# Second attention's scores on VectorE: eight multiply-and-sum calls for each group of heads, or one product and one sum

## The chip, the cores and the metric

The kernel runs on one core of one Trainium2 chip. The metric is the device time of one execution in microseconds (us); below, a time "before" is that of the kernel without the change. A core has five engines that run their own instruction streams and wait for each other by semaphores: PE (TensorE, matrix products, with PEld for its weight loads), DVE (VectorE), ACT (ScalarE), POOL (GpSimd) and SP (which here only issues transfers).

## What is computed

One decoder layer in f32 on x of 4 batches x 512 tokens x 256 channels: a linear attention, a second attention with a short window, and a mixture of 64 experts (8 for each token) with shared experts, each followed by a residual sum and a layer norm. The change lies in the scores of the second attention. Cut to that, the reference is:

```
def _L0_xattn_ref(q, kv, seg_id, ...):
    kv_c = kv @ w_kv_comp
    qc = q @ w_q_down
    q_nope = (qc @ w_q_up).reshape(b, lq, H, HD)
    q_rope = _rope((qc @ w_q_rope).reshape(b, lq, H, R), ...)
    k_nope = (kv_c @ w_k_up).reshape(b, lk, H, HD)
    k_rope = _rope(kv_c @ w_k_rope, ...)
    scale = 1.0 / np.sqrt(HD + R)
    scores = (einsum('bqhd,bkhd->bhqk', q_nope, k_nope) + einsum('bqhr,bkr->bhqk', q_rope, k_rope)) * scale
    good = (k_idx <= q_seg) & (k_idx >= q_seg - LOOKBACK)
    attn = softmax(where(good, scores, neg))
    ...
x = _layernorm(x + _L0_xattn_ref(x, ctx_1024, itok_BxS_0_511, ...))
```

With LOOKBACK = 2 each query sees three keys at most. The kernel gathers for each query its own three key rows (64 latent and 64 rotary channels), takes the differences of two of them to the third (`dj`: two keys x 128 channels for each query), and needs for 16 heads x 2 keys the sum over 128 channels of query times key difference, times the scale.

## The kernel before

A batch of 512 tokens is worked as four tiles of 128 tokens (partitions). The first 500 us treat the four batches in a software pipeline, `body(c, a, b)`: in one pass the second attention and the router of batch b, the first attention of batch a = b + 1, and the input products of batch c = b + 2 are interleaved in an order that is written out by hand on each engine. The last batch's second half is a body of its own, `alone`. After that a loop over the experts' blocks (`wgu`, `wd`, gathers of `expert_rows`, scattered sums into `acc`) takes the rest; the change doesn't touch it.

The scores of one tile come in four groups of four heads. For a group PE makes one product `queries` (L646, L658): 128 tokens x 512 columns (4 heads x 128 channels) into one PSUM bank; the four groups go to banks X0 to X3 (bank4 to bank7), and for the first half of the last batch to S1, S2 and S3 in turn (`queries_ahead`, L668). DVE reads the bank in `scores` (L1304): for each of 4 heads and 2 keys one call of tensor_tensor_reduce, which multiplies 128 columns of the bank with 128 columns of `dj`, scales and sums them into one column of `sc`, so eight calls for a group. In the instruction stream each call is two instructions, the product with its running sum and the reading of the accumulator (both L1314). The products themselves go to a tile that nobody reads (`junk`, the bytes of `p1`; in `alone` for two groups `cl`). The eighth call of a group raises the semaphore `dv_ttr`. PE waits for `dv_ttr` before it writes a bank again, and in `scored` (L671) before the input products of batch c take the banks.

In a pass the order on DVE is: the two late groups of tile 0, `gated` (L1260), tile 1, `features` (L1265), tile 2, `key_values` (L1272, L1273), tile 3, then `maximum` (L1325 on: masks are added to the scores in L1331, the maximum over the three keys is subtracted), `attend` (L1277), `softmax` (L1340 to L1342, `at`), `weigh` (L1349, `p1`), `latents` (L1357, `cl`). The two early groups of tile 0 are done at the end of the pass before (`early(scores, 0, EARLY)`), ahead of the last `shared_down` (L1446). The exponential between `maximum` and `softmax` is ACT's (L1056); on ACT's queue it stands behind the gate of batch c (L1005), which waits for PE's input product L570 and through it for the load of `xT` on SP's queue (L360). POOL's part of the weighing (L1786, `p2`) waits for `at`; on POOL's queue it stands behind `dispatch` (L1795), 32 indirect transfers that write the rows of the batch before to the experts' lists. In the last batch the scores of tiles 0 and 1 are done group by group between the router and shared experts of the batch before (`scores_ahead`, L1320), and tiles 2 and 3 in `alone` (L1482 on).

```
for g in groups:
    dve.wait_ge(sm["pe_Q"], n(b, 16, t * 4 + g + 1))
    dve.wait_ge(sm["dv_ttr"], n(b, 16, max(t * 4 + g - 1, 0)))
    for h in range(HG):
        for j in range(2):
            last = v.tensor_tensor_reduce(out=..., in0=..., in1=dj[:, t, j, :], scale=..., accum_out=...)
    last.then_inc(sm["dv_ttr"], 1)
```

Of the kernel before, what the change touches and what calls it, by code (L numbers as in the profile page):

```python
# [36 lines left out]
P = 128  # L37
# [33 lines left out]
def decoder_layer(nc, a_in):  # L71
    ctx = ExitStack()
    with ctx:
# [5 lines left out]
        def sem(name):  # L79
            return ctx.enter_context(nc.semaphore(name))  # L80

        def dram(name, shape, dt=F32):
# [190 lines left out]

        ld_w0, ld_bg, ld_wc, ld_w1, ld_w2, ld_in, st_fill, st_pad, st_blk, ld_tab, w_ld, ld_x, gath, disp, disp2 = (
            sem(s) for s in ("ld_w0", "ld_bg", "ld_wc", "ld_w1", "ld_w2", "ld_in", "st_fill", "st_pad", "st_blk", "ld_tab", "w_ld", "ld_x", "gath", "disp", "disp2"))
        COUNTED = ("pe_set pe_kcat pe_in pe_qT pe_kv pe_den pe_on pe_y pe_x1T pe_qc pe_Q pe_cT pe_o pe_x2T "
                   "pe_lg pe_sgu pe_shT pe_sd pe_rk pe_cnt pe_base "
                   "ac_set ac_k ac_g ac_e ac_qT ac_v ac_mean ac_den ac_rec ac_n ac_x1T ac_qc ac_x1 ac_ex ac_cT ac_x2T ac_el ac_st "
                   "ac_shT ac_own "
                   "dv_set dv_z dv_f dv_bd dv_rec dv_oT dv_mv1 dv_x1p dv_x1 dv_ttr dv_L dv_A dv_p1 dv_c dv_x2p dv_mv2 dv_x2 "  # L280
                   "dv_parts dv_sel dv_stg dv_slot dv_sh dv_acc dv_end "
# [50 lines left out]
        def quads_of(eng):  # L332

            eng.wait_ge(ld_tab, 32)
            return eng.value_load(quads_dram[0:1, 0:1], min_val=1, max_val=NBLK_MAX // UB)
# [14 lines left out]
        def _(sp):  # L350
# [104 lines left out]
            sp.wait_ge(sm["dv_end"], 2 + CREDIT)  # L455
            sp.dma_start(blk_dram.rearrange("(h p) v -> p h v", p=P), tabi[:]).then_inc(st_blk, 16)
            sp.dma_start(quads_dram, qi[0:1, 0:1]).then_inc(st_blk, 16)
            sp.dma_start(ring_dram, ringi[:]).then_inc(st_blk, 16)
            sp.wait_ge(st_blk, 48)
            step_table = tabs[:].rearrange("o (q v) -> o q v", v=QW)  # L460
# [739 lines left out]
        def _(dve):  # L1200
# [103 lines left out]
            def scores(b, t, groups=range(H2 // HG), weighed=0, use=None, out=junk):  # L1304
                if t == 0:
                    dve.wait_ge(sm["po_D"], n(b, 1, 1))
                if t == weighed:
                    dve.wait_ge(sm["dv_c"], n(b, NT, weighed))
                for g in groups:
                    dve.wait_ge(sm["pe_Q"], n(b, 16, t * 4 + g + 1))  # L1310
                    dve.wait_ge(sm["dv_ttr"], n(b, 16, max(t * 4 + g - 1, 0)))
                    for h in range(HG):
                        for j in range(2):
                            last = v.tensor_tensor_reduce(  # L1314
                                out=out[:, g % 2, 2 * h + j, :], in0=(use or (X0, X1, X2, X3)[g])[:, h * KD:(h + 1) * KD], in1=dj[:, t, j, :],
                                scale=float(HD + ROPE) ** -0.5, scalar=0.0, op0=ALU.mult, op1=ALU.add,
                                accum_out=sc[:, t, j + 1, g * HG + h:g * HG + h + 1])
                    last.then_inc(sm["dv_ttr"], 1)

# [5 lines left out]
            def maximum(b, ts=ALL):  # L1325
                dve.wait_ge(sm["po_mask"], n(b, 1, 1))
                dve.wait_ge(sm["dv_ttr"], n(b, 16, 4 * ts.stop))
                mb = [msk[:, j, ts].unsqueeze(2).broadcast_to([P, size(ts), H2]) for j in range(WIN)]
                v.tensor_copy(lg3[:, ts, 0, :], mb[0])
                for j in (1, 2):  # L1330
                    last = v.tensor_tensor(lg3[:, ts, j, :], sc[:, ts, j, :], mb[j], ALU.add)  # L1331
                link(last)
# [149 lines left out]
            def alone(b):  # L1482
# [5 lines left out]
                scores(b, 2, range(0, 2), out=cl[:].rearrange("p s (i k) -> p s i k", k=KD))  # L1488
                dve.wait_ge(sm["dv_ttr"], n(b, 16, 10))
                for t in tiles(FIRST):  # L1490
# [448 lines left out]
```

## Time and profile before

| what | value |
|---|---|
| time before, median of 3 runs | 975.1 us (973.03 to 976.65) |
| the profiled execution's own time | 978.03 us |
| its span in the profile | 976.2 us |
| busy: PE, PEld | 819.1 us (84%), 573.9 us (59%) |
| busy: DVE, ACT, POOL | 519.8 us (53%), 296.3 us (30%), 535.8 us (55%) |
| instructions on DVE | 2625 |
| chain that ended last | PE 50%, DVE 17%, issue 14%, POOL 8%, DMA 5% |

The times are device microseconds of the core. A profile belongs to one execution, here 0.3% above the median of the runs; the span is the part of it between the first and the last instruction. Busy shares are means over stages with different limits, so what a change in one stage is worth is read from the rows of that stage. In the trace's order of time a row has its start, its duration, the engine, the line of the kernel, the operation, the tiles that it writes and reads, and in brackets how long its engine had been idle before it and what released it. Durations of DVE instructions overlap: the distance from one start to the next is what an instruction costs in a row of them.

### The profile page before, as it was taken

What the parts mean: (1) busy time and instruction counts of PE and PEld (TensorE: products, weight loads), DVE (VectorE), ACT (ScalarE), POOL (GpSimd) and SP (SyncE); (2) the same over time, 40 slices, a digit from 0 to 9 for tenths busy, and PEclk for the clock granted to TensorE, in tenths of its full rate; (3) what the DMA queues carried; (4) which work ended last, traced back from release to release, by engine and by line L of the source; (5) the groups of instructions that cost most, each with busy time, mean ns of one, the idle gap of its engine ahead of it and who ended that gap; (6) DMA issues with size and microseconds to landing.
All of it is one profiled execution on the core that took longest, in us unless ns stands there. A gap on an engine that the chain in (4) does not pass through costs nothing.

```text
span 976.2 us, 16912 instructions
## 1 busy us (share of the span) xinstructions
PE 819.1 (84%) x3643; PEld 573.9 (59%) x3644; DVE 519.8 (53%) x2625; ACT 296.3 (30%) x763; POOL 535.8 (55%) x512
## 2 busy tenths in 40 slices
PE   5869789897989498577659999999999998999940
PEld 2544456555755475355437777777677775777730
DVE  2255775797579848965713343343334342434326
ACT  2332132213321211011124444444344442444413
POOL 1430086377737763853735666666466654565644
PEclk9979898998999699877779999999899998999985
DMA  8659712240313126720346789988789897688767
GB/s 240 159 158 270 243 33 76 75 159 34 101 45 140 54 66 248 244 95 27 131 128 110 139 187 214 222 195 201 178 181 209 179 196 174 131 181 172 119 155 251
DMA packets 109648, 149.38 MB, mean 153 GB/s; under 512 B 14304, under 2 KB 89033, under 8 KB 109417
## 3 DMA queue, kind: packets, MB, share of 16 engines
q1 hardware_dynamic: 78025, 102.36, 36.3%
q0 software_dynamic: 31008, 46.09, 24.4%
q10 hardware_dynamic: 576, 0.52, 0.2%
q8 instruction: 11, 0.18, 0.1%
q14 instruction: 28, 0.23, 0.1%
HBM read 83.94 MB, written 64.99 MB: 153 GB/s over the span
## 4 chain that ended last, share of the span: by engine, by line
PE 50%; DVE 17%; issue 14%; POOL 8%; DMA 5%; SPq 4%; ACT 1%; ACTq 0%; DVEq 0%; POOLq 0%
PE bank L900 16%; PE bank L920 13%; POOL expert_rows L1795 5%; PE bank L688 4%; DVE p L1314 3%; DMA xg<-expert_rows 3%; PE bank L893 3%; PE bank L913 3%; PE bank L570 3%; PE bank L679 2%; DVE cl L1357 1%; PE bank L629 1%; DVE g L1390 1%; DMA fc<-acc 1%; PE bank L705 1%
## 5 line engine op out<-in xcount | busy, mean ns | idle before, releaser
L1845 POOL DMA_INDIRECT acc<-ye,tw x164 | 255.8, 1560 | 184.6 <-ACT ye L1176 119.5
L900 PE MATMUL bank<-wgu,xgT 128*128 x672 | 216.4, 466 | 0.0
L1795 POOL DMA_INDIRECT expert_rows<-stg,slot x128 | 125.7, 982 | 96.6 <-DVE slot L1434 57.9
L920 PE MATMUL bank<-wd,hT 88*128 x656 | 158.5, 385 | 0.0
L900 PEld LDWEIGHTS bank<-wgu,xgT 128*128 128x128 f32 x672 | 123.3, 194 | 55.1 <-issue 3.0
L920 PEld LDWEIGHTS bank<-wd,hT 88*128 88x128 f32 x656 | 120.0, 193 | 13.7
L1625 DVE TENSOR_TENSOR hh<-sg,bank 128x176 f32<-128x176 f32 x166 | 56.0, 337 | 131.0 <-ACT sg L1169 131.0
L1630 DVE COPY hT<-bank 88x256 f32<-88x256 f32 x166 | 62.6, 415 | 106.1 <-PE bank L913 106.0
L1314 DVE CUSTOM_DVE_ANT_0 p<-bank,dj 128x128 f32<-128x128 f32 x496 | 106.4, 285 | 10.4 <-PE bank L658 10.3
L1169 ACT ACTIVATE sg<-bank 128x176 f32<-128x176 f32 x166 | 52.6, 317 | 170.5 <-PE bank L900 170.5
L1176 ACT ACTIVATE ye<-bank,tw 128x256 f32<-128x256 f32 x164 | 77.4, 473 | 72.2 <-PE bank L920 37.2
L570 PE MATMUL bank<-wcat,xT 128*128 128x512 f32 x128 | 63.9, 635 | 12.4 <-ACT wkc L975 6.4
L1786 POOL TENSOR_TENSOR p<-at,dj 128x1024 f32<-128x1024 f32 x16 | 36.1, 2269 | 65.7 <-DVE at L1342 58.2
L893 PE MATMUL bank<-ident,xg 128*128 128x128 f32 x336 | 53.4, 278 | 18.2 <-DMA xg<-expert_rows 18.0
L893 PEld LDWEIGHTS bank<-ident,xg 128*128 128x128 f32 x336 | 41.7, 142 | 43.7 <-DMA xg<-expert_rows 23.2
L688 PE MATMUL bank<-wo,cT 128*128 128x256 f32 x256 | 60.6, 391 | 2.7 <-issue 1.4
L1164 ACT ACTIVATE xgT<-bank 128x256 f32<-128x256 f32 x168 | 56.1, 381 | 17.2 <-PE bank L893 17.1
L658 PE MATMUL bank<-mabs,qcT 96*128 96x512 f32 x112 | 54.9, 616 | 5.1 <-DVE ac L1446 2.8
L688 PEld LDWEIGHTS bank<-wo,cT 128*128 128x128 f32 x256 | 49.1, 197 | 11.0 <-issue 3.0
L679 PE MATMUL bank<-ident,cl 128*128 128x128 f32 x128 | 22.9, 338 | 35.8 <-DVE cl L1357 34.3
L913 PE MATMUL bank<-ident,hh 128*88 128x128 f32 x332 | 51.1, 275 | 0.1
L570 PEld LDWEIGHTS bank<-wcat,xT 128*128 128x128 f32 x128 | 24.5, 206 | 41.9 <-issue 39.4
(247 smaller groups left out, 1076.1 us busy)
## 6 DMA issues: line engine op xcount, KB each, us to landing
xg<-expert_rows SPq DMA_DIRECT2D x170, 160.5 KB, 2.4
wgu<-in_wgu SPq DMA_DIRECT2D x48, 352.0 KB
expert_rows<-pad SPq DMA_DIRECT2D x1, 10272.0 KB, 44.5
wd<-in_wd SPq DMA_DIRECT2D x48, 176.0 KB
wgu<-in_wgu SPq DMA_DIRECT2D x1, 5632.0 KB
acc<-zero SPq DMA_DIRECT2D x2, 2048.0 KB, 34.6
key_table<-kcs SPq DMA_DIRECT2D x12, 256.0 KB
wd<-in_wd SPq DMA_DIRECT2D x1, 2816.0 KB
```

The source lines that it names most:

```text
L570: last = mm(bk[:, :], xT[:, k, t * P:(t + 1) * P], wcat[:, k, w0:w0 + 2 * C], start=(k == 0), stop=(bk is ab and k == KC - 1))
L688: mm(use[3][:, 0:C], cT[t % 2][:, i, :], wo2[:, i, :], start=(i == 0), stop=False)
L893: last = tr(bank[2 + u % 2][:, k * P:(k + 1) * P], xg[u][:, k * P:(k + 1) * P], ident[:])
L900: last = mm(bank[u % 2][:, 0:2 * I_R], xgT[u][:, k, :], wgu[:, place[u], k, :].rearrange("p o i -> p (o i)"), start=(k == 0), stop=(k == K ...
L913: last = tr(bank[4 + u % 2][0:IH, i * P:(i + 1) * P], hh[u % 2][:, i * IH:(i + 1) * IH], ident[:])
L920: last = mm(bank[6 + u % 2][:, 0:C], hT[u % 2][:, i, :], wd[:, place[u], i, :].rearrange("p o c -> p (o c)"), start=(i == 0), stop=(i == 1))
L1164: f(xgT[u][:], bank[2 + u % 2][:, 0:C].rearrange("p (k t) -> p k t", k=KC), ACT.Copy).then_inc(me["ac_xT"][u], 1)
L1176: f(ye[u][:], bank[6 + u % 2][:, 0:C], ACT.Copy, scale=tw[u][:, 1:2]).then_inc(me["ac_y"][u], 1)
L1314: last = v.tensor_tensor_reduce(out=out[:, g % 2, 2 * h + j, :], in0=(use or (X0, X1, X2, X3)[g])[:, h * KD:(h + 1) * KD], in1=dj[:, t, j, :],
L1630: v.tensor_copy(hT[u % 2][:], bank[4 + u % 2][0:IH, 0:2 * P].rearrange("p (i t) -> p i t", i=2)).then_inc(me["dv_hT"][u], 1)
L1795: g.indirect_dma_start(rows, bass.IndirectOffsetOnAxis(ap=slot[:, t, i:i + 1], axis=0), stg[:, t, :], None).then_inc(disp if t < NT // 2 e ...
L1845: g.indirect_dma_start(acc_all, bass.IndirectOffsetOnAxis(ap=tw[u][:, 0:1].bitcast(I32), axis=0), ye[u][:], None, compute_op=ALU.add).then ...
```

## The change

In `scores` the eight calls of a group become one tensor_tensor of 4 heads x 2 keys x 128 channels (1024 columns; the bank's columns are read once for each key, the key differences once for each head) and one tensor_reduce that sums 128 columns eight times. The product raises `dv_ttr`, so PE's waits now mean that the bank has been read; a new semaphore `dv_red` is raised by the sum. A product waits until the sum before last is done (it uses the same half of the scratch tile), a sum waits for its product. Products and sums are staggered: with several groups in a call, the sum of a group is issued behind the product of the next. The scale moves from the scores to `maximum`, whose addition of the mask becomes a scalar_tensor_tensor of the same size. To free a semaphore for `dv_red`, `st_blk` is dropped and `ld_tab` counts its three transfers as well.

```diff
             def quads_of(eng):
-            eng.wait_ge(ld_tab, 32)
+            eng.wait_ge(ld_tab, 48 + 32)
...
-            sp.dma_start(blk_dram.rearrange("(h p) v -> p h v", p=P), tabi[:]).then_inc(st_blk, 16)
-            sp.dma_start(quads_dram, qi[0:1, 0:1]).then_inc(st_blk, 16)
-            sp.dma_start(ring_dram, ringi[:]).then_inc(st_blk, 16)
-            sp.wait_ge(st_blk, 48)
+            sp.dma_start(blk_dram.rearrange("(h p) v -> p h v", p=P), tabi[:]).then_inc(ld_tab, 16)
+            sp.dma_start(quads_dram, qi[0:1, 0:1]).then_inc(ld_tab, 16)
+            sp.dma_start(ring_dram, ringi[:]).then_inc(ld_tab, 16)
+            sp.wait_ge(ld_tab, 48)
...
-                for g in groups:
+                def summed(g):
+
+                    dve.wait_ge(sm["dv_ttr"], n(b, 16, t * 4 + g + 1))
+                    v.tensor_reduce(sc[:, t, 1:WIN, g * HG:(g + 1) * HG].rearrange("p j h -> p h j"),
+                                    out[:, g % 2].rearrange("p (h j) k -> p h j k", j=2), AX.X, ALU.add).then_inc(sm["dv_red"], 1)
+
+                for i, g in enumerate(groups):
                     dve.wait_ge(sm["pe_Q"], n(b, 16, t * 4 + g + 1))
-                    dve.wait_ge(sm["dv_ttr"], n(b, 16, max(t * 4 + g - 1, 0)))
-                    for h in range(HG):
-                        for j in range(2):
-                            last = v.tensor_tensor_reduce(
-                                out=out[:, g % 2, 2 * h + j, :], in0=(use or (X0, X1, X2, X3)[g])[:, h * KD:(h + 1) * KD], in1=dj[:, t, j, :],
-                                scale=float(HD + ROPE) ** -0.5, scalar=0.0, op0=ALU.mult, op1=ALU.add,
-                                accum_out=sc[:, t, j + 1, g * HG + h:g * HG + h + 1])
-                    last.then_inc(sm["dv_ttr"], 1)
+                    dve.wait_ge(sm["dv_red"], n(b, 16, max(t * 4 + g - 1, 0)))
+                    v.tensor_tensor(out[:, g % 2].rearrange("p (h j) k -> p h j k", j=2),
+                                    (use or (X0, X1, X2, X3)[g])[:, :].rearrange("p (h k) -> p h k", k=KD).unsqueeze(2).broadcast_to([P, HG, 2, KD]),
+                                    dj[:, t, :, :].unsqueeze(1).broadcast_to([P, HG, 2, KD]), ALU.mult).then_inc(sm["dv_ttr"], 1)
+                    if i:
+                        summed(groups[i - 1])
+                summed(groups[-1])
...
-                dve.wait_ge(sm["dv_ttr"], n(b, 16, 4 * ts.stop))
+                dve.wait_ge(sm["dv_red"], n(b, 16, 4 * ts.stop))
...
-                    last = v.tensor_tensor(lg3[:, ts, j, :], sc[:, ts, j, :], mb[j], ALU.add)
+                    last = v.scalar_tensor_tensor(lg3[:, ts, j, :], sc[:, ts, j, :], float(HD + ROPE) ** -0.5, mb[j], ALU.mult, ALU.add)
...
-                dve.wait_ge(sm["dv_ttr"], n(b, 16, 10))
+                dve.wait_ge(sm["dv_red"], n(b, 16, 10))
```

The lines behind the change move down by five: of the changed kernel L1318 is the product, L1312 the sum, L1336 the addition of the mask.

How the instructions stand now is shown at two places of DVE's order. The first is tile 1 of a pass of the loop, behind `gated` (`qk`); p1 is the scratch tile, bank4 to bank7 hold the query products of groups 0 to 3. Before, the first calls of group 0 (eight such pairs stand in a row, then the next bank's):

```order
L1260 SCALAR_TENSOR_TENSOR qk<-gate,bank0 128x512
L1310 REGISTER_ALU
L1314 ISA p1,sc<-bank4,dj 128x128
L1314 ISA sc 128x1
L1314 ISA p1,sc<-bank4,dj 128x128
L1314 ISA sc 128x1
```

Now, the first three groups of the same tile:

```order
L1260 SCALAR_TENSOR_TENSOR qk<-gate,bank0 128x512
L1316 REGISTER_ALU
L1318 TENSOR_TENSOR p1<-bank4,dj 128x1024
L1316 REGISTER_ALU
L1318 TENSOR_TENSOR p1<-bank5,dj 128x1024
L1312 TENSOR_REDUCE sc<-p1 128x4x2
L1316 REGISTER_ALU
L1318 TENSOR_TENSOR p1<-bank6,dj 128x1024
L1312 TENSOR_REDUCE sc<-p1 128x4x2
```

The sum of group 0 stands behind the product of group 1, and the product of group 2 directly behind the sum of group 0, whose half of the scratch tile it writes.

The second is the last batch in `alone`, where two groups of tile 2 use `cl` as their scratch tile between `weigh` (p1) and `latents`. Before (sixteen pairs stand there):

```order
L1349 TENSOR_TENSOR p1<-at,dj 128x1024 x2
L1314 ISA cl,sc<-bank4,dj 128x128
L1314 ISA sc 128x1
L1314 ISA cl,sc<-bank4,dj 128x128
L1314 ISA sc 128x1
```

Now:

```order
L1354 TENSOR_TENSOR p1<-at,dj 128x1024 x2
L1318 TENSOR_TENSOR cl<-bank4,dj 128x1024
L1318 TENSOR_TENSOR cl<-bank5,dj 128x1024
L1312 TENSOR_REDUCE sc<-cl 128x4x2 x2
L1362 TENSOR_TENSOR cl<-p1,p2 128x1024 x2
```

Here both products come first and both sums behind them, and the writing of `cl` by `latents` follows the second sum.

## Rows read from the trace of the kernel before

**Rows 1.** Busy time by stretch: PE, PEld, DVE, ACT, POOL, clock, DMA, GB/s.

```profile
190.00:226.00 36.00, 34.23 (x132) 18.56 (x131) 32.58 (x274) 7.17 (x18) 25.87 (x28) 1.00 0.43 151
...
232.00:238.00 6.00, 5.91 (x29) 5.43 (x29) 5.87 (x6) 2.64 (x6) 4.78 (x3) 0.58 0.00 0
```

**Rows 2.** DVE in order of time, tile 1 of batch 1.

```profile
200.73 0.28 DVE L1314 CUSTOM_DVE_ANT_0 p<-bank,dj 128x128 f32<-128x128 f32 x1
200.94 0.08 DVE L1314 DVE_READ_ACCUMULATOR2_ANT sc<- 128x1 f32 x1
200.94 0.29 DVE L1314 CUSTOM_DVE_ANT_0 p<-bank,dj 128x128 f32<-128x128 f32 x1
...
207.48 0.70 DVE L1265 SCALAR_TENSOR_TENSOR qk<-qk,eqk 128x512 f32<-128x512 f32 x1
```

**Rows 3.** POOL and DVE in order of time, end of batch 1's scores.

```profile
222.63 1.00 POOL L1795 DMA_INDIRECT expert_rows<-stg,slot  x1 [0.30 <-issue]
225.84 4.79 POOL L1786 TENSOR_TENSOR p<-at,dj 128x1024 f32<-128x1024 f32 x2 [2.21 <-DVE at L1342]
...
225.47 0.29 DVE L1342 TENSOR_TENSOR at<-ex,den 128x128 f32<-128x128 f32 x1
```

**Rows 4.** DVE in order of time: long instructions that follow each other.

```profile
231.64 1.21 DVE L1349 TENSOR_TENSOR p<-at,dj 128x1024 f32<-128x1024 f32 x1
232.77 0.67 DVE L1260 SCALAR_TENSOR_TENSOR qk<-gate,bank 128x512 f32<-128x512 f32 x1
...
142.27 1.21 DVE L1349 TENSOR_TENSOR p<-at,dj 128x1024 f32<-128x1024 f32 x1
143.52 1.23 DVE L1357 TENSOR_TENSOR cl<-p 128x1024 f32<-128x1024 f32 x1
```

**Rows 5.** Groups by line and shape, DVE: busy, mean ns, idle before, releaser.

```profile
L1420 DVE TENSOR_REDUCE ws<-wsel 128x4 f32<-128x256 f32 x3 | 1.2, 410 | 0.0
...
L1420 DVE TENSOR_REDUCE ws<-wsel 128x2 f32<-128x128 f32 x2 | 0.6, 281 | 0.0
...
L1419 DVE TENSOR_REDUCE chosen<-selm 128x64 f32<-128x256 f32 x4 | 2.4, 593 | 0.0
```

**Rows 6.** DVE and PE in order of time, batch 0.

```profile
85.20 0.29 DVE L1314 CUSTOM_DVE_ANT_0 p<-bank,dj 128x128 f32<-128x128 f32 x1 [2.41 <-PE bank L658]
...
121.30 0.37 DVE L1340 TENSOR_REDUCE den<-ex 128x64 f32<-128x192 f32 x1 [5.10 <-ACT ex L1056]
...
116.35 3.75 PE L570 MATMUL bank<-wcat,xT 128*128 128x512 f32 x4 [5.01 <-DMA xT<-in_xT]
```

**Rows 7.** PE in order of time, behind `cl` in batches 0 and 1.

```profile
128.66 1.09 PE L679 MATMUL bank<-ident,cl 128*128 128x128 f32 x8 [2.69 <-DVE cl L1357]
...
231.77 1.97 PE L679 MATMUL bank<-ident,cl 128*128 128x128 f32 x8 [5.05 <-DVE cl L1357]
```

**Rows 8.** DVE and POOL in order of time, batch 2.

```profile
301.70 0.69 DVE L1260 SCALAR_TENSOR_TENSOR qk<-gate,bank 128x512 f32<-128x512 f32 x1 [1.45 <-issue]
...
327.65 4.79 POOL L1786 TENSOR_TENSOR p<-at,dj 128x1024 f32<-128x1024 f32 x2 [1.69 <-DVE at L1342]
```

**Rows 9.** DVE, POOL and PE in order of time, last batch.

```profile
403.24 0.37 DVE L1329 COPY lg<-msk 128x32 f32<-128x32 f32 x1
...
411.62 2.42 DVE L1357 TENSOR_TENSOR cl<-p 128x1024 f32<-128x1024 f32 x2
...
420.52 0.29 DVE L1314 CUSTOM_DVE_ANT_0 p<-bank,dj 128x128 f32<-128x128 f32 x1 [2.98 <-PE bank L658]
...
431.95 0.42 DVE L1363 TENSOR_TENSOR x2p<-bank,x 128x256 f32<-128x256 f32 x1 [3.16 <-PE bank L690]
...
407.94 3.89 POOL L1786 TENSOR_TENSOR p<-at,dj 128x1024 f32<-128x1024 f32 x2
...
413.06 1.94 PE L679 MATMUL bank<-ident,cl 128*128 128x128 f32 x8 [8.56 <-DVE cl L1357]
```

**Rows 10.** The page's costliest groups, the line of the scores.

```profile
L1314 DVE CUSTOM_DVE_ANT_0 p<-bank,dj 128x128 f32<-128x128 f32 x496 | 106.4, 285 | 10.4 <-PE bank L658 10.3
```

More of the change, by code:

```diff
@@ L271, in decoder_layer @@
         inputs_in = ((X0, X1), (X2, X3), (S3, S1), (S2, S0))
-        ld_w0, ld_bg, ld_wc, ld_w1, ld_w2, ld_in, st_fill, st_pad, st_blk, ld_tab, w_ld, ld_x, gath, disp, disp2 = (
-            sem(s) for s in ("ld_w0", "ld_bg", "ld_wc", "ld_w1", "ld_w2", "ld_in", "st_fill", "st_pad", "st_blk", "ld_tab", "w_ld", "ld_x", "gath", "disp", "disp2"))
+        ld_w0, ld_bg, ld_wc, ld_w1, ld_w2, ld_in, st_fill, st_pad, ld_tab, w_ld, ld_x, gath, disp, disp2 = (
+            sem(s) for s in ("ld_w0", "ld_bg", "ld_wc", "ld_w1", "ld_w2", "ld_in", "st_fill", "st_pad", "ld_tab", "w_ld", "ld_x", "gath", "disp", "disp2"))
         COUNTED = ("pe_set pe_kcat pe_in pe_qT pe_kv pe_den pe_on pe_y pe_x1T pe_qc pe_Q pe_cT pe_o pe_x2T "
@@ L279, in decoder_layer @@
                    "ac_shT ac_own "
-                   "dv_set dv_z dv_f dv_bd dv_rec dv_oT dv_mv1 dv_x1p dv_x1 dv_ttr dv_L dv_A dv_p1 dv_c dv_x2p dv_mv2 dv_x2 "
+                   "dv_set dv_z dv_f dv_bd dv_rec dv_oT dv_mv1 dv_x1p dv_x1 dv_ttr dv_red dv_L dv_A dv_p1 dv_c dv_x2p dv_mv2 dv_x2 "
                    "dv_parts dv_sel dv_stg dv_slot dv_sh dv_acc dv_end "
```

## The prediction, made before the changed kernel ran

> **What bounds the kernel now.** I first read busy time by stretch, to see who is full while the scores run. In the 36 us of batch 1's scores DVE is busy for 32.58 and POOL for 25.87, with PE at 34.23 [rows 1]; PE's number proves little, since its instructions are pipelined. So I went to DVE in order of time. A call there is a product of 0.28 to 0.29 us and a reading of the accumulator of 0.08 us, but the next product starts together with that reading, 0.21 us after the one before. The 32 calls of a tile stand between 200.73 and the start of `features` at 207.48: 6.75 us for four groups, 1.69 for one, without a gap [rows 2]. Then I asked who waits for the end of this stream. POOL's 32 transfers for batch 0 run beside it; the last starts at 222.63, and then POOL is idle for 2.21 us until DVE has made `at` [rows 3]. The page's chain puts this place down to POOL and "issue", but the engine that comes last is DVE. In batch 2 it is the same, with POOL idle for 1.69 us [rows 8]. There every us that DVE's stream grows moves all that follows, and what follows has no spare time up to the experts' loop, which starts only when the last rows are written.
>
> **The price of a group after the change.** It is two instructions of 1024 columns. The nearest row for the product is `weigh`, also an f32 tensor_tensor of 1024 with operands repeated along a dimension: 1.21 us, and the next instruction starts 1.13 us after it; that next one reads a PSUM bank, 512 columns in 0.67 us, so a bank is read at the same pace [rows 4]. The nearest row for the sum is L1420, which also sums neighbouring columns: 281 ns for 128 and 410 ns for 256, so 1.01 ns a column and 410 + 768 x 1.01 = 1186 ns for 1024 [rows 5]. I take 1.21 us for both, 1.14 from start to start, and 1.25 where the next instruction waits for the end of this one, as `cl` behind `weigh` (142.27 to 143.52) [rows 4]. In a tile of four groups the order is product, product, sum, product, sum, product, sum, sum. A product waits for the sum directly ahead of it twice (the half of the scratch tile), so a tile costs 6 x 1.14 + 2 x 1.25 = 9.34 us, 2.59 more than now. Two groups alone (tile 0's early and late halves) have no such wait: 4 x 1.14 = 4.56 against 3.38, +1.18. A single group (the last batch) has its sum behind its own product: 1.25 + 1.14 = 2.39 against 1.69, +0.70. Bounds of the price: at least 1.01 ns x 1024 with nothing fixed, 1.03 us for each instruction, +0.37 for a group; at most a sum at the pace of L1419, which reads 256 columns with a stride in 593 ns [rows 5]: (593 - 152) / 256 = 1.72 ns a column (152 is what L1420 leaves beside its columns), so 1.92 us, 1.84 from start to start, and +1.34 for a group. The sum here reads neighbouring columns, so I stay with L1420.
>
> **Batch by batch.** In batches 0 to 2 the stream is two halves and three tiles: 2 x 1.18 + 3 x 2.59 = 10.1 us more.
> - Batch 0: the stream starts at 85.20. At its end DVE waits 5.10 us for ACT's exponential, which is held by the gate of batch 2, and that by PE's L570, which starts at 116.35, when `xT` has landed [rows 6]. These 5.10 are cover: 10.1 - 5.1 = 5.0. PE may start L570 when the first two products of tile 3 are done, estimated at 117, so this stays as it is. But PE's gap ahead of `cl` grows from 2.69 us to 8, and after a gap of 5.05 in batch 1 the same eight transposes take 1.97 us in place of 1.09 [rows 7], in a stretch granted 0.58 of full clock, a mean of the levels of 1.2 and 2.4 GHz [rows 1]: +0.9. Sum 5.9.
> - Batch 1: nothing covers it. POOL's transfers end where they did. 10.1.
> - Batch 2: DVE stands idle for 1.45 us ahead of `gated` [rows 8], for PE's input product behind the last `shared_down`. The early half delays that product by its 1.18, the late half's 1.18 goes into the idle time: 10.1 - 1.2 = 8.9.
> - Batch 3: eight single groups ahead of `maximum` at 403.24, in a stretch that DVE fills: 8 x 0.70 = 5.6. POOL's weighing starts at 407.94 and takes 3.89, so it has ended before DVE comes to `cl`, now at 411.62. Two groups with `cl` as scratch: 1.18, and 0.1 as `cl` must wait for the second sum. PE waits for `cl` (8.56 us). The next five groups are covered by DVE's waits for PE, 2.98 us at 420.52 and 3.16 at 431.95 [rows 9]. The last group is bare: 0.7. Sum 7.6.
>
> The rest costs nothing that I can price: the mask's addition has the same 64 columns or fewer (ten instructions in all); `st_blk` and `ld_tab` hold the same transfers in the same order; on PE, ACT, POOL and SP no instruction is added or moved. PE gets its banks earlier, after a product instead of after eight calls, but within the stream it is DVE that PE waits for.
>
> Sum: 5.9 + 10.1 + 8.9 + 7.6 = 32.5 us, made against the profiled execution's 978.0: 1010.5. The median of the runs lies 2.9 us below that execution, so the forecast for the median is 975.1 + 32.5 = **1007.6 us**.
>
> **A rule against a row.** What speaks for the change is that 1024 instructions become 128. The Trainium skill (VectorE: DVE Perf Modes, The DRAIN you can't avoid, and Rules for kernel authors) says that each op is followed by a flush of the pipeline and the next doesn't start before it is over, and that one should therefore minimize the number of ops. By that rule the time would be the first rival's 969 us. The trace disagrees for these calls: 0.21 us from start to start against 0.29 of duration [rows 2]. The same page (Two Vector instructions with no wait between them) says that an op that isn't held starts earlier, which these rows bear out.
>
> **Rivals.**
> - Faster: each instruction runs to its end before the next begins. Then a group costs 8 x (0.285 + 0.08) = 2.92 now [rows 2, 10] and 2 x 1.21 = 2.42 after: -0.5 for a group, -8 for a stream. It would decide where DVE is last, and only until POOL is: batch 0 nothing (`xT`), batch 1 at most 2.2, batch 2 at most 1.7 (POOL's idle times), batch 3 some 2.2 (until POOL's first half of 3.89 us is ready, and the last group). 975.1 - 6.1 = 969. Against it: 32 calls in 6.75 us. 4 in 100.
> - Slower by more: the sum runs at L1419's pace. +1.34 for a group is +21.5 for a stream: 16.4 + 0.9, 21.5, 21.5 - 1.5 = 20, and 8 x 1.34 + 4.0 = 14.7 in batch 3, together 73.5: 1049. For it: it writes eight results that lie apart. Against it: its reads lie together. 6 in 100.
> - Less slow: the earlier release of banks takes away DVE's waits for PE ahead of scores, 10.3 us in all [rows 10]. Those waits are for order on PE as well (attention products, `shared_down`), not for banks alone. All of it would leave 32.5 - 10.3 = 22.2: 997. 4 in 100.
>
> **How the numbers follow.** The forecast has 86 in 100. Its range: at the lower bound of the price the batches give 0.9 + 0.9 (PE's transposes), 6.0, 5.2 and 4.1, so 17 us, 992. At the upper end every instruction waits for the one ahead (2.50 for a group, +0.81, a stream +13): 7.9 + 0.9, 13, 11.5, 8.9, so 42 us, 1017, and if PE's transposes get slower in the three other batches as well, 1020. I give 992 to 1020, which takes in the less slow rival and leaves out the two others. A measurement of this kernel can tell about 0.5% (5 us) from no change. Faster by more than that: 0.04, the first rival. Slower: 0.95. Within: 0.01.
>
> **What would show it right or wrong.** In the profile of the changed kernel: 128 instructions at L1318 and L1312 of about 1.21 us each; a tile of four groups in 9.3 us, between `gated` and `features` in batch 1; POOL idle for some 12 us behind its transfers in batch 1 and 10.5 in batch 2; in batch 0 DVE's wait for the exponential all but gone; the experts' loop starting some 32 us later and no longer than now. The prediction is wrong if the sums take clearly less or more than 1.2 us, if products and sums start much closer than 1.14 us apart, or if POOL still comes last in batches 1 and 2.

## The result, and the profile after

| what | before | after |
|---|---|---|
| median of 4 runs each | 975.88 us (973.03 to 977.0) | 1010.63 us (1008.35 to 1013.51) |
| ratio, 95% interval | 1 | 1.0367 (1.033 to 1.0405) |
| profiled execution, span | 978.03, 976.2 us | 1011.34, 1009.5 us |
| busy DVE, POOL, PE | 519.8, 535.8, 819.1 us | 561.4, 539.0, 827.2 us |
| instructions on DVE | 2625 | 1729 |
| first pair of the experts' transposes (PE, L893) | 505.06 | 538.66 |

The change makes the kernel 3.7% slower. All of it arises ahead of the experts' loop, whose first transposes start 33.60 us later; from there to the end it is 471.1 us before and 470.8 after. (The expectations below name 506.05 and 539.53 for the loop's start. That is the second pair of transposes; the text takes the first.)

The two new groups by line and shape (busy, mean ns of one, idle before them and its releaser), of the changed kernel:

```profile
L1318 DVE TENSOR_TENSOR p<-bank,dj 128x1024 f32<-128x1024 f32 x62 | 74.3, 1218 | 10.3 <-PE bank L658 8.2
L1312 DVE TENSOR_REDUCE sc<-p 128x8 f32<-128x1024 f32 x62 | 73.7, 1212 | 0.3
```

They answer to [rows 10] (two more of each use `cl`). DVE in order of time, tile 1 of batch 1, as in [rows 2]:

```profile
206.98 2.36 DVE L1318 TENSOR_TENSOR p<-bank,dj 128x1024 f32<-128x1024 f32 x2
209.25 1.21 DVE L1312 TENSOR_REDUCE sc<-p 128x8 f32<-128x1024 f32 x1
210.56 1.23 DVE L1318 TENSOR_TENSOR p<-bank,dj 128x1024 f32<-128x1024 f32 x1
211.71 1.21 DVE L1312 TENSOR_REDUCE sc<-p 128x8 f32<-128x1024 f32 x1
213.02 1.22 DVE L1318 TENSOR_TENSOR p<-bank,dj 128x1024 f32<-128x1024 f32 x1
214.16 2.34 DVE L1312 TENSOR_REDUCE sc<-p 128x8 f32<-128x1024 f32 x2
216.41 0.68 DVE L1265 SCALAR_TENSOR_TENSOR qk<-qk,eqk 128x512 f32<-128x512 f32 x1
```

From the first product to `features` it is 9.43 us, against 6.75 before. A start that waits for the instruction directly ahead comes after 1.31 us (209.25 to 210.56), one that doesn't after 1.13 to 1.15.

POOL and DVE where the scores of batches 1 and 2 end, as in [rows 3, 8]:

```profile
239.73 0.29 DVE L1347 TENSOR_TENSOR at<-ex,den 128x128 f32<-128x128 f32 x1
240.10 4.79 POOL L1791 TENSOR_TENSOR p<-at,dj 128x1024 f32<-128x1024 f32 x2 [12.07 <-DVE at L1347]
...
352.13 4.79 POOL L1791 TENSOR_TENSOR p<-at,dj 128x1024 f32<-128x1024 f32 x2 [12.06 <-DVE at L1347]
```

POOL now stands idle for 12 us behind its transfers, where it was 2.21 and 1.69. In batch 0 it is ACT that waits, and DVE has no idle time left ahead of L1345, where there were 5.10 us [rows 6]:

```profile
126.58 0.36 ACT L1056 ACTIVATE ex<-lg 128x192 f32<-128x192 f32 x1 [4.71 <-DVE lg L1340]
126.97 0.37 DVE L1345 TENSOR_REDUCE den<-ex 128x64 f32<-128x192 f32 x1
```

Stage by stage, with each step's size as the prediction had it (`at` is the end of a batch's scores):

| stretch | before, us | after, us | difference | predicted |
|---|---|---|---|---|
| span's start to the first score product | 85.20 | 85.66 | +0.46 | 0 |
| batch 0, to `at` | 37.16 | 42.37 | +5.21 | 5.0 |
| `at` to batch 1's first product | 68.45 | 66.72 | -1.73 | +0.9 |
| batch 1, to `at` | 34.66 | 44.98 | +10.32 | 10.1 |
| `at` to batch 2's first product | 67.60 | 67.02 | -0.58 | 0 |
| batch 2, to `at` | 34.21 | 45.00 | +10.79 | 8.9 |
| `at` to batch 3's first product | 59.48 | 59.24 | -0.24 | 0 |
| batch 3, to `cl` of the first half | 24.86 | 33.26 | +8.40 | 6.9 |
| `cl` to the loop | 93.44 | 94.41 | +0.97 | 0.7 |
| sum | | | +33.60 | 32.5 |

### The profile page after: what moved, and what is told of

Read it like the earlier page. It is cut to its first block, busy times and chain, and to the rows that moved or that the text cites. A ratio compares the mean times of both kernels' runs of the same rounds, so it can differ in the third digit from the quotient of the medians.

```text
span 1009.5 us, 16017 instructions
## 1 busy us (share of the span) xinstructions
PE 827.2 (82%) x3643; PEld 575.5 (57%) x3644; DVE 561.4 (56%) x1729; ACT 296.6 (29%) x763; POOL 539.0 (53%) x512
## 4 chain that ended last, share of the span: by engine, by line
PE 50%; DVE 16%; issue 16%; DMA 6%; POOL 6%; SPq 3%; ACT 1%; DVEq 0%; ACTq 0%; POOLq 0%
PE bank L900 16%; PE bank L920 12%; PE bank L688 5%; POOL expert_rows L1800 3%; PE bank L893 3%; PE bank L913 3%; DMA xg<-expert_rows 3%; PE bank L570 3%; DVE p L1318 2%; PE bank L658 2%; PE bank L679 2%; DMA acc<-ye,tw 2%; DVE cl L1362 1%; PE bank L629 1%; DVE p L1354 1%
## 5 line engine op out<-in xcount | busy, mean ns | idle before, releaser
L1791 POOL TENSOR_TENSOR p<-at,dj 128x1024 f32<-128x1024 f32 x16 | 39.0, 2447 | 94.8 <-DVE at L1347 87.4
L1318 DVE TENSOR_TENSOR p<-bank,dj 128x1024 f32<-128x1024 f32 x62 | 74.3, 1218 | 10.3 <-PE bank L658 8.2
L1312 DVE TENSOR_REDUCE sc<-p 128x8 f32<-128x1024 f32 x62 | 73.7, 1212 | 0.3
L658 PE MATMUL bank<-mabs,qcT 96*128 96x512 f32 x112 | 58.8, 646 | 14.4 <-DVE ac L1451 7.5
L570 PE MATMUL bank<-wcat,xT 128*128 128x512 f32 x128 | 63.1, 629 | 8.7 <-ACT wkc L975 7.6
L893 PE MATMUL bank<-ident,xg 128*128 128x128 f32 x336 | 53.6, 278 | 19.5 <-DMA xg<-expert_rows 19.4
L893 PEld LDWEIGHTS bank<-ident,xg 128*128 128x128 f32 x336 | 41.9, 142 | 45.2 <-DMA xg<-expert_rows 24.0
L688 PE MATMUL bank<-wo,cT 128*128 128x256 f32 x256 | 61.0, 393 | 2.7 <-ACT kv0T L1063 1.4
L1164 ACT ACTIVATE xgT<-bank 128x256 f32<-128x256 f32 x168 | 56.3, 381 | 18.4 <-PE bank L893 18.1
L679 PE MATMUL bank<-ident,cl 128*128 128x128 f32 x128 | 23.5, 344 | 43.4 <-DVE cl L1362 41.8
L688 PEld LDWEIGHTS bank<-wo,cT 128*128 128x128 f32 x256 | 49.3, 197 | 10.7 <-issue 2.8
```

The lines of the kernel that those rows point to most:

```text
L570: last = mm(bk[:, :], xT[:, k, t * P:(t + 1) * P], wcat[:, k, w0:w0 + 2 * C], start=(k == 0), stop=(bk is ab and k == KC - 1))
L658: mm((X0, X1, X2, X3)[g][:, :], qcT[:, t * P:(t + 1) * P], mabs[:, g * HG:(g + 1) * HG, :], start=True, stop=True).then_inc(sm["pe_Q"], 1)
L688: mm(use[3][:, 0:C], cT[t % 2][:, i, :], wo2[:, i, :], start=(i == 0), stop=False)
L893: last = tr(bank[2 + u % 2][:, k * P:(k + 1) * P], xg[u][:, k * P:(k + 1) * P], ident[:])
L1312: v.tensor_reduce(sc[:, t, 1:WIN, g * HG:(g + 1) * HG].rearrange("p j h -> p h j"), out[:, g % 2].rearrange("p (h j) k -> p h j k", j=2), ...
L1318: v.tensor_tensor(out[:, g % 2].rearrange("p (h j) k -> p h j k", j=2), (use or (X0, X1, X2, X3)[g])[:, :].rearrange("p (h k) -> p h k", k ...
```

## The experiments

The theory: after the change DVE comes last in every batch, and what it loses is the columns that pass through it, 2.3 us for a group against 1.69. The rivals put the price into the number of instructions and waits, into the rest of the change, or into the banks' release. Total times differ by some us between executions and chips (the part from the loop's start to the end took 466 to 477 us in the profiles of these runs), so a run of one us or two is read from its stages: times from the first score product of batch 0 to each `at` (the last batch has two, one for each half), and to the loop.

| profile | batch 0 | batch 1 | batch 2 | 3, half 1 | 3, half 2 | loop |
|---|---|---|---|---|---|---|
| before | 37.16 | 140.27 | 242.08 | 320.39 | 352.55 | 419.86 |
| r1, before again | 34.05 | 135.78 | 238.47 | 316.96 | 349.14 | 416.17 |
| after | 42.37 | 154.07 | 266.09 | 349.71 | 384.49 | 453.00 |
| r0, after again | 42.78 | 154.47 | 266.49 | 350.08 | 384.86 | 453.48 |
| e1, short sum | 38.81 | 139.43 | 238.71 | 318.98 | 352.87 | 420.12 |
| e2, sum twice | 60.76 | 190.55 | 320.27 | 414.68 | 454.30 | 522.64 |
| e3, calls kept | 38.93 | 143.64 | 245.41 | 323.73 | 355.88 | 423.00 |
| e7, release by sum | 42.38 | 154.07 | 266.25 | 349.67 | 384.48 | 452.99 |
| e4, four scratch places | 41.18 | 152.43 | 261.84 | 347.23 | 383.46 | 451.75 |
| e5, sums later | 42.77 | 152.59 | 262.59 | 346.53 | 381.37 | 449.94 |
| e6, scores first | 42.77 | 154.47 | 266.47 | 350.09 | 383.88 | 451.77 |
| e8, all three | 41.17 | 149.77 | 259.94 | 345.40 | 379.59 | 447.64 |
| e10, before, split | 32.10 | 138.36 | 238.38 | 317.89 | 349.79 | 415.98 |

**The kernels again.** No edit.

> The changed kernel once more, as it is, so that the next three can be set beside it on one chip: 1010.6 within 3 us, loop start at 539.5 within 0.5.

1011.82 us, and every time of its row is within 0.48 of the first profile's. The changed kernel repeats itself. (Counted from the span's start the loop begins at 540.23, 1.57 later; 1.09 of that lies ahead of the first score product.)

> The kernel before once more, for a second profile: first score product to the loop's first transposes 419.9 us in the first profile. Theory: within 1 us of it but for batch 0, where the load of `xT` sets the gate and a few us of difference between executions are possible, as in the run with the calls kept (423.0).

971.08 us, and the difference is larger than expected: 3.1 us in batch 0 and 1.4 more up to `at` of batch 1. In batch 0 it is the load of `xT`, as expected: L570 starts at 113.74, not 116.35, and DVE waits 1.97 us for the exponential, not 5.10 [rows 6]. So the cover of batch 0 is no fixed number. The changed kernel has none left: its L570 doesn't wait for `xT` but stands behind PE's own products (L608, L612), which wait 1.8 us for DVE (L1273), and starts at 119.09, where the prediction had estimated 117; DVE doesn't wait for the exponential. In r0 those products took 3.78 and 3.42 us in place of 1.98 and 1.85, L570 started at 123.51, and DVE waited 0.43 us: the difference of 42.37 and 42.78. The other 1.4 stands ahead of batch 1's first product, where PE's logits (L705, sixteen products) took 1.90 us here, and 3.51 in the first profile, there at a granted clock of 0.66 (160 to 170).

**The rest of the change alone.** The loop over the eight calls is put back, with scale 1; `maximum`, the merged semaphore and all else stay as changed.

```diff
-                    v.tensor_tensor(...)
-                    if i:
-                        summed(groups[i - 1])
-                summed(groups[-1])
+                    for h in range(HG):
+                        for j in range(2):
+                            last = v.tensor_tensor_reduce(..., scale=1.0, ...)
+                    last.then_inc(sm["dv_ttr"], 1)
```

> The rest of the change alone: the eight calls stay, the scale sits in the mask's addition, one semaphore counts the table's transfers. Theory (all of the loss is in the product and the sum): the time of the kernel before, 975.9 within 3 us, and the loop starts at 506 within 1. Rival (the moved scale or the merged semaphore costs something, the 0.8 us that the forecast lacked): the loop starts at 506.8 or later, or the loop itself is longer than the 470.1 us that it and what follows take before (976.2 - 506.05).

979.56 us, 0.999 of the kernel before on the same chip (0.9969 to 1.0011). In its profile both signs named for the rival are there, the loop starting at 509.19 and taking 476.5 to the end; but that execution, 987.58 us, was the longest of its twelve. The stages from batch 1's `at` on are those of before within 0.2 us. Up to there it is 3.4 us later, in the two stretches in which two executions of the kernel before differ as well: `xT` landed later still (L570 at 119.11, 6.86 us of wait for the exponential), and behind `cl` PE's transposes (L679, 1.97 in place of 1.09) and products (L688, 4.39 in place of 3.62) ran at a granted clock of 0.70, where the first profile has 1.00. So product and sum are the loss, to within the 3 us of that interval.

**Columns or instructions.** The sum takes 16 of each score's 128 columns:

```diff
-     out[:, g % 2].rearrange("p (h j) k -> p h j k", j=2), AX.X, ALU.add)
+     out[:, g % 2].rearrange("p (h j) k -> p h j k", j=2)[:, :, :, 0:16], AX.X, ALU.add)
```

> Left out: each sum takes only the first 16 of the 128 columns of a score, so the routing behind it is another; read are the times up to the start of the experts' loop (first L893; before 506.05, after 539.53), not the total. Theory (the price is DVE's columns): the sum falls from 1.21 us to about 0.28 (281 ns for 128 columns at L1420 before), 0.2 to 0.25 from start to start, a group costs 1.14 + 0.25 = 1.4 and a stream of sixteen 22 to 23 us, less than the 27 of the eight calls. DVE then comes ahead of POOL in batches 1 and 2: no idle time of POOL ahead of its weighing there (2.21 and 1.69 before), and the loop starts at 500 to 505. Rival (the price is in the number of instructions, semaphores and links, 128 of each as in the changed kernel): a group stays at 2 us or more and the loop starts at 525 or later.

```profile
L1312 DVE TENSOR_REDUCE sc<-p 128x8 f32<-128x128 f32 x62 | 15.9, 279 | 0.3
...
328.92 0.96 POOL L1800 DMA_INDIRECT expert_rows<-stg,slot  x1 [0.30 <-issue]
329.91 3.76 POOL L1791 TENSOR_TENSOR p<-at,dj 128x1024 f32<-128x1024 f32 x2
331.92 2.84 DVE L1362 TENSOR_TENSOR cl<-p 128x1024 f32<-128x1024 f32 x1 [4.14 <-POOL p L1791]
```

The rows are a group by line, and POOL and DVE at the end of batch 2. With the same number of instructions, semaphores and waits the loss is gone: the sum falls to 279 ns, and 1212 - 279 over 896 columns is 1.04 ns a column. POOL has no idle time ahead of its weighing, and DVE now waits for it, 4.14 us: POOL's transfers are the bound, as expected. The gain over the eight calls was put too high: on the same chip the loop starts 2.9 us earlier than with the calls kept (420.12 against 423.00), since the bound in batches 1 and 2 is POOL, and batch 0 hangs on `xT`, for which L570 waits 8.45 us and DVE, through ACT, 10.47.

**The sum twice.** A first sum, into a place that nobody reads, ahead of each sum.

```diff
+                    v.tensor_reduce(sc[:, t, 0, ...], out[:, g % 2]..., AX.X, ALU.add)
                     v.tensor_reduce(sc[:, t, 1:WIN, ...], out[:, g % 2]..., AX.X, ALU.add).then_inc(sm["dv_red"], 1)
```

> Each sum is issued twice (the first one's results go to a place that nobody reads). Theory (in every batch DVE comes last after the change, with no cover left): +1.14 us for each of 64 groups, 18.2 in batches 0, 1 and 2 each and 8 x 1.14 + 4 x 1.14 = 13.7 in the last batch: the loop starts 68 us later than the changed kernel's 539.5, at 607 (bounds 603 to 612), and the total is 1010.6 + 68 = 1079. Rival (some batch has something else that comes last, or idle time of DVE takes part of it): a batch whose stage grows by clearly less than 18 us; if two batches were covered by half, 589 and 1061.

1079.34 us, as the theory has it. Against the changed kernel batches 0 to 2 take 18.4, 18.1 and 17.7 us more and the last one 15.6 (10.8 and 4.8). A further sum for each of sixteen groups is 18.2 us, so in batches 0 to 2 there is hardly any cover left: a us of DVE in the scores is a us of the kernel. The last batch covers 2.6 us of it, less than the 4.5 that were expected.

**The banks' release.** PE's three waits, in `queries`, `queries_ahead` and `scored`, count the sums:

```diff
-                        pe.wait_ge(sm["dv_ttr"], n(b, 16, 4 * (t - 1) + g + 1))
+                        pe.wait_ge(sm["dv_red"], n(b, 16, 4 * (t - 1) + g + 1))
```

> PE gets a bank back when the sum is done and no longer when the product is done, as in the changed kernel. Theory (the earlier release is worth nothing inside a stream, since DVE comes to a bank again four groups, 9.4 us, later): the time of the changed kernel, 1010.6, plus 0 to 1 us. Rival (the earlier release takes DVE's waits for the query products away; they went from 10.3 us before to 8.2): +2 us or more, loop start at 541.5 or later.

The loop starts where it did (452.99 against 453.00), and batches 0, 1 and 3 are the same within 0.03 us each. That the end agrees so closely is in part luck: batch 2 is 1.68 us shorter (43.32), and the way to it is 1.84 longer. At the start of batch 2:

```profile
313.61 1.12 PE L658 MATMUL bank<-mabs,qcT 96*128 96x512 f32 x2 [2.11 <-DVE ac L1451]
314.57 1.88 PE L570 MATMUL bank<-wcat,xT 128*128 128x512 f32 x4
318.38 0.69 DVE L1260 SCALAR_TENSOR_TENSOR qk<-gate,bank 128x512 f32<-128x512 f32 x1
```

The four input products take 1.88 us where the changed kernel's took 3.24, and DVE's idle time ahead of `gated`, 1.44 us there, is gone (the changed kernel's rows stand with the early sums below). On the way to batch 2 PE's logits took 2.98 in place of 1.90, in a stretch granted 0.66 (280 to 290) and not 1.00. DVE's waits for the query products are 7.7 us in all, and 8.2 with the early release. The total, 1.0327 of before on that chip (1.027 to 1.0383), says nothing finer. So the early release saves none of these waits, and the less slow rival falls.

**The linked starts.** Groups 2 and 3 of a tile take `p2` as scratch, so a product waits for the sum four back:

```diff
...
-                    dve.wait_ge(sm["dv_red"], n(b, 16, max(t * 4 + g - 1, 0)))
+                    dve.wait_ge(sm["dv_red"], n(b, 16, max(t * 4 + g - (3 if own else 1), 0)))
...
```

> A scratch place of its own for each of four groups (p1 and p2), so that a product waits for the sum four groups back and never for the instruction directly ahead of it. Theory (a linked start costs 1.31 us where an unlinked one costs 1.14, twice in a tile): a tile falls from 9.43 to 9.1 us, 3 tiles x 3 batches x 0.33 = 3 us earlier at the loop's start, 536.5, and 1007.5 in all. Rival (the distance is the instruction's own length, 1.21, and the wait adds little): 9.3 us or more for a tile, less than 1.5 us earlier.

```profile
210.15 1.21 DVE L1315 TENSOR_REDUCE sc<-p 128x8 f32<-128x1024 f32 x1
211.27 1.22 DVE L1321 TENSOR_TENSOR p<-bank,dj 128x1024 f32<-128x1024 f32 x1
212.40 1.21 DVE L1315 TENSOR_REDUCE sc<-p 128x8 f32<-128x1024 f32 x1
```

DVE in tile 1 of batch 1: 1.12 us from sum to product, and a tile takes 9.03 (207.88 to 216.91). Against the first profile batch 0 is 1.19 us shorter and batch 1 1.08, as hoped for; batch 2 is 2.89 shorter, of which e7 shows 1.68 without this edit, since here too the four input products took 1.88 us behind a wait of 2.10. But only 1.7 us reach the loop (against r0): 1.8 are lost ahead of batch 3, where PE's logits take 2.83 us in place of 1.90 at a granted clock of 0.54, and 1.4 between `cl` and `at` in the last batch's second half, where PE ran at 0.50 in the second 5 us behind `cl` and r0 at 0.69.

**The early sums behind the last shared_down.** The two early products stay, their sums move.

```diff
...
-                early(scores, 0, EARLY)
+                early(scores, 0, EARLY, 0, None, junk, "p")
                 ahead(scores_ahead, range(5, 8))
                 second(shared_down, 3)
+                early(scores, 0, EARLY, -1, None, junk, "s")
```

> At the end of a pass the two early sums stand behind the last shared_down. Theory (in batch 2 the idle 1.45 us ahead of `gated` stayed because shared_down on DVE came 1.18 us later, and PE's wait for it, 2.10 us, also made the four input products slower, 3.24 us against 1.88): PE waits for shared_down about 0 to 0.3 us, the four products take 1.9, DVE has no idle time at L1260 in batch 2 (1.44 in the changed kernel) and less in batch 1 (0.80), and the loop starts 1.5 to 2.5 us earlier, at 537 to 538. Rival (the slower products come from elsewhere, and the idle time is the instruction stream's own): idle 1.2 or more at L1260, the loop at 539 or later.

Of the changed kernel, PE and DVE at the start of batch 2, then busy time by stretch (PE, PEld, DVE, ACT, POOL, clock, DMA, GB/s):

```profile
311.28 0.41 DVE L1451 SCALAR_TENSOR_TENSOR ac<-bank,stg 128x256 f32<-128x256 f32 x1
311.74 1.51 PE L658 MATMUL bank<-mabs,qcT 96*128 96x512 f32 x2 [2.10 <-DVE ac L1451]
313.04 3.24 PE L570 MATMUL bank<-wcat,xT 128*128 128x512 f32 x4
318.21 0.69 DVE L1260 SCALAR_TENSOR_TENSOR qk<-gate,bank 128x512 f32<-128x512 f32 x1 [1.44 <-issue]
```

```profile
313.00:316.00 3.00, 3.00 (x5) 1.16 (x4) 2.71 (x3) 0.00 (x0) 2.27 (x3) 0.54 0.45 158
```

With the sums moved:

```profile
308.87 0.41 DVE L1452 SCALAR_TENSOR_TENSOR ac<-bank,stg 128x256 f32<-128x256 f32 x1
310.30 1.88 PE L570 MATMUL bank<-wcat,xT 128*128 128x512 f32 x4
...
315.97 0.67 DVE L1260 SCALAR_TENSOR_TENSOR qk<-gate,bank 128x512 f32<-128x512 f32 x1
```

PE no longer waits, its input products take 1.88, DVE's idle time is gone, and the loop starts 3.5 us earlier (1.9 in batch 1, 2.0 in batch 2), more than expected. So with PE's wait for this shared_down gone nothing holds `gated`. The wait alone doesn't hold it either: in e7 and e4 PE waited as long, its products ran at full clock, and `gated` came without idle time. What held it was the wait together with slower products behind it; that the clock falls because of the wait isn't shown.

**DVE's scores ahead of its weighing** in the last batch, `alone`: the two lines of `weigh` stand behind the two groups of tile 2.

```diff
-                for t in tiles(FIRST):
-                    weigh(b, t)
                 dve.wait_ge(sm["pe_cT"], n(b, NT, 0))
                 scores(b, 2, range(0, 2), out=cl[:]...)
+                for t in tiles(FIRST):
+                    weigh(b, t)
```

> In the last batch the two groups of tile 2 stand ahead of DVE's weighing of tiles 0 and 1, so that POOL's weighing has DVE's scores and not DVE's weighing beside it. Theory (DVE's and POOL's weighing hold each other up when they start together: 4.07 us for two DVE instructions against 2.36 before, 5.77 against 3.89 on POOL): POOL's half takes 4.8 to 5.0 with the scores beside it as in batches 1 and 2, DVE's two 2.4 when POOL has ended, and `cl` comes 1 to 1.7 us earlier (443.2 to 442.5 against 444.25). Rival (DVE's weighing is slow for another reason): it still takes 4 us and `cl` stays at 444 or later.

The changed kernel, POOL and DVE in order of time:

```profile
435.63 4.07 DVE L1354 TENSOR_TENSOR p<-at,dj 128x1024 f32<-128x1024 f32 x2
435.68 5.77 POOL L1791 TENSOR_TENSOR p<-at,dj 128x1024 f32<-128x1024 f32 x2 [4.01 <-DVE at L1347]
439.62 2.34 DVE L1318 TENSOR_TENSOR cl<-bank,dj 128x1024 f32<-128x1024 f32 x2
444.25 2.36 DVE L1362 TENSOR_TENSOR cl<-p 128x1024 f32<-128x1024 f32 x2
```

With the scores first:

```profile
436.94 2.35 DVE L1318 TENSOR_TENSOR cl<-bank,dj 128x1024 f32<-128x1024 f32 x2
437.11 3.76 POOL L1791 TENSOR_TENSOR p<-at,dj 128x1024 f32<-128x1024 f32 x2 [4.04 <-DVE at L1347]
441.45 2.35 DVE L1354 TENSOR_TENSOR p<-at,dj 128x1024 f32<-128x1024 f32 x2
443.72 2.35 DVE L1362 TENSOR_TENSOR cl<-p 128x1024 f32<-128x1024 f32 x2
```

From `at` to `cl` it is 6.92 us in place of 8.88 (`at` starts at 436.80 and 435.37), 1.96 less and more than expected, and the loop starts 1.7 earlier than in r0. DVE's weighing is back at 2.35. POOL's was expected at 4.8 to 5.0 and takes 3.76: with scores beside it nothing is held up at all. The 4.79 of batches 1 and 2 has a weighing of DVE beside it, and in e1's batch 2, where that one is over earlier, POOL takes 3.76. In the kernel before, DVE had all but finished its weighing when POOL began at 407.94 and took 3.89 [rows 9]:

```profile
405.85 2.36 DVE L1349 TENSOR_TENSOR p<-at,dj 128x1024 f32<-128x1024 f32 x2
```

The Trainium skill (SBUF — State Buffer, Who interferes with whom) says that a VectorE instruction with two inputs in SBUF contends with a GpSimd instruction that reads SBUF, that the contention is an exclusive lock on a port pair that the two share, and that a VectorE instruction with a single SBUF input doesn't contend. The trace agrees: `weigh` reads `at` and `dj`, the product a PSUM bank and `dj`, and the four weighings side by side take 5.82 us (435.63 to 441.45), nearly the 6.11 that 2.35 and 3.76 make one after the other.

**All three edits together.**

> The changed kernel with the four scratch places, the early sums behind the last shared_down, and the scores ahead of the weighing in the last batch together. From the first score product of batch 0 to the loop's first transposes: 453.5 in the changed kernel run again, 451.8, 449.9 and 451.8 with one of the three each. Theory (what is left is DVE's columns, 2.26 us for a group at the best against 1.69): the three add up to 7 us, 446.5 (444 to 449), still 26 us behind the 419.9 of the kernel before, and about 1004 us. Rival (they hang together on TensorE's granted clock and take the same time away): 449.5 or more.

1003.02 us, 1.0317 of before on that chip (1.0275 to 1.0358), loop at 447.64: 5.8 us better than r0 by the stages, inside the theory's 444 to 449 but 1.1 short of the 7 that the three would add up to. Against r1, the kernel before on the same chip, the loop still starts 31.5 us later.

**The kernel before, with the same shared_down earlier.** It stands between the two early groups.

```diff
-                early(scores, 0, EARLY)
+                early(scores, 0, range(0, 1))
                 ahead(scores_ahead, range(5, 8))
                 second(shared_down, 3)
+                early(scores, 0, range(1, 2), -1)
```

> The kernel before, with the last shared_down of a pass between the two early groups and not behind them. Theory (as with the sums moved in the changed kernel: PE's input products of a pass wait for this shared_down, 1.01 us in batch 2): they start up to 1 us earlier, DVE's 1.45 us of idle time ahead of `gated` in batch 2 falls to about 0.5, POOL's idle time behind its transfers falls from 2.21 and 1.69 by up to 1 in each batch, and the loop starts 0.5 to 2 us earlier, too little to be told by the times alone. Rival (DVE now waits for shared_down's product, which is ready at about the end of the first group): nothing gained, or up to 0.7 lost.

972.35 us, 1.0002 of before (0.9978 to 1.0026), loop at 415.98 against r1's 416.17. Batch 0 takes 32.10, with no wait for the exponential at all. In batch 2 it does what the theory says: no idle time ahead of `gated`, POOL's falls from 1.69 to 0.43. In batch 1 it doesn't: POOL's grows from 2.21 to 3.52, with 3.04 us of idle time ahead of DVE's late groups in place of 2.14. No version here beats the kernel before.

## Why the prediction held, and where it didn't

Its sum was 32.5 us and the loop starts 33.6 later; the median moved by 34.75 (forecast 1007.6, measured 1010.63). Step by step:

- **The price of an instruction** held: 1.21 for both, measured 1.218 and 1.212. A tile was to cost 9.34 and costs 9.43; the linked start is 1.31, not 1.25. The slower rival (the sum at L1419's pace) needed a sum of 1.92 us; the faster one (each instruction runs to its end) needed calls that don't overlap, and the short sum shows that the price goes with the columns.
- **Batch 1**, +10.1, measured 10.32, but not by the sum's own terms. Three tiles give 3 x 2.68 = 8.04 and the early half 1.15. The late half takes 6.61 us against 3.38, +3.23 in place of 1.18, as DVE waits 1.12 us for a query product and 0.80 for L570, both behind the same shared_down as in batch 2: with the sums moved neither wait is there. PE's products behind it were slower as well, 2.07 us in place of 1.13 and 2.64 in place of 1.88. And 2.14 us of idle time ahead of it are gone, which the prediction didn't have ("nothing covers it"): 8.04 + 1.15 + 3.23 - 2.14 = 10.28. That its 10.1 was met is luck: 2.05 us more in the late half and 2.14 less ahead of it.
- **Batch 0**, 10.1 - 5.1 = 5.0, measured 5.21. The cover was rightly named and rightly sized for that execution, but r1 and e3 show 1.97 and 6.86 in place of 5.10, and e10 none, so this term belongs to the execution and not to the kernel. It may be why the medians are further apart than the profiles' loops; that isn't shown.
- **PE's slower transposes**, +0.9, failed. The eight transposes did take 1.97 us behind a gap of 7.79, but the stretch to batch 1's first product became 1.73 shorter: PE waits for the second `cl` there in any case, and its logits took 2.40 in place of 3.51, at a granted clock of 0.75 (167.7 to 170.3) in place of 0.50 (162.2 to 165.9).
- **Batch 2**, 8.9, measured 10.79: the step that failed is "the late half's 1.18 goes into the idle time". The 1.45 us stayed (1.44), and the late half, up to `gated`, took 6.60 us (311.61 to 318.21) in place of 4.91. That the early half delays PE's input products was in the prediction; what they would cost behind the longer wait (2.10 us in place of 1.01) was not. The group's product and the four input products took 1.51 and 3.24 us, at 0.54 of full clock, in place of 1.12 and 1.88. Moving the sums took wait and idle time away. Where the products ran at full clock behind the same wait (e7), the late half took 4.91, no idle time was left, and batch 2 took 43.32, 9.11 more than before and within 0.2 of the forecast. So this term belongs to the execution, too.
- **Batch 3**, 7.6, measured 9.4. Eight single groups cost 5.55, predicted 5.6. The term that was too small is the way from `at` to `cl`, 2.85 and not 1.3. POOL was free when `at` came (idle for 4.01 us), so the two weighings ran side by side; the prediction had POOL end before `cl`, but didn't ask what it would then do beside DVE's weighing.
- **The less slow rival** falls with the release by the sum; **the rest costs nothing** is borne out by the calls kept.

So the price of a group was right by its mechanism, but the sum came out close by luck, as errors of both signs stood in it: 0.9 + 1.7 + 0.8 us that were not lost between the batches, and 1.9 + 1.5 more that were lost inside batches 2 and 3.

## What to carry to other kernels

Price a merged instruction by its columns, from a row of the same shape, and not by how many instructions it replaces: 16 instructions at 0.21 us for two were cheaper than two that each pass 1024 columns. Before counting idle time of an engine as cover, follow what it waits for: where that chain begins with the same engine, the idle time can move along, as in batch 2. And when one engine becomes late, look at what the others will now do at the same moment as it, and read cover that a load gives from more than one execution.

## What the runs showed of the hardware

- **A multiply-and-sum call with its accumulator reading costs 0.21 us from start to start for 128 columns** [rows 2], 1.69 for 1024, less than a plain product (1.14) and a plain sum (1.14) one after the other.
- **A wait for the instruction directly ahead costs 0.17 to 0.19 us**: 1.31 against 1.12 to 1.14, in the changed kernel and with four scratch places. The Trainium skill (VectorE: DVE Perf Modes, The DRAIN you can't avoid) reports eight copies that took as long with a semaphore after each as with one after the last. Here a start that waits for the semaphore of the instruction ahead differs from one that doesn't, and the measurement decides.
- **Two weighings at the same time** take 4.07 us on DVE and 5.77 on POOL, in place of 2.35 and 3.76; two of POOL's with one of DVE's beside them take 4.79.
- **The granted clock is not the same from one execution of the same stretch to the next.** Behind the same wait of PE of about 2.1 us in batch 2 the four input products took 3.24 and 3.22 us in the changed kernel's two profiles and 3.22 in e6, and 1.88 in e4 and e7. A single profile doesn't price such a wait.
- **An idle stretch of DVE whose cause stays open.** Where batch 1's late groups begin, behind the jump back of DVE's loop, DVE stood idle for 2.14 us before (twice, and with the calls kept) and 3.04 with the split, but the changed kernel shows none and the short sum 0.28. No run here tells why.
